# Rope scores of a latent-attention layer summed over 64 rows instead of 128

**Profiler page.** The page is one execution under the profiler, slowest core; times in us unless marked ns, Lnnn a source line. Parts: engine busy times, 40 slices in busy tenths (PEclk is TensorE's granted clock), DMA queues, the critical chain, the costliest instruction groups (busy, mean ns, idle before and its releaser), DMA issues.

```text
span 3628.2 us, 49321 instructions; the slowest of 8 cores (3612.2 to 3628.2 us)
## 1 busy us (share of the span) xinstructions
PE 3319.7 (91%) x17144; PEld 1576.3 (43%) x17144; DVE 1202.0 (33%) x2163; ACT 889.9 (25%) x1700; POOL 348.1 (10%) x627
## 2 busy tenths in 40 slices
PE   7999996777777777789999999999999999999998
PEld 3444443444444444344444444444444444444443
DVE  2334445655665565545411101101221111110114
ACT  2221004656666565612201010100001010010001
POOL 1000001111111111100000000000000000000000
PEclk9999998999999999999999999999999999999999
DMA  9211211000001000153344444445567655544445
GB/s 161 44 23 27 40 27 16 6 7 3 7 5 30 13 14 12 31 140 107 115 76 76 76 77 76 80 76 110 111 122 158 124 112 88 111 76 76 88 88 144
DMA packets 82810, 251.39 MB, mean 69 GB/s; under 512 B 8656, under 2 KB 19024, under 8 KB 80400
## 3 DMA queue, kind: packets, MB, share of 16 engines
q0 software_dynamic: 52784, 178.90, 30.4%
q1 hardware_dynamic: 28640, 65.14, 5.2%
q10 hardware_dynamic: 1152, 4.19, 0.3%
HBM read 393.01 MB, written 33.55 MB: 118 GB/s over the span
## 4 chain that ended last, share of the span: by engine, by line
PE 56%; DVE 1%; DMA 0%; issue 0%; ACT 0%; DVEq 0%; POOL 0%; ACTq 0%; POOLq 0%
PE pF L874 34%; PE pF L897 16%; PE pF L852 6%; DMA h_fm<-ow_l 0%; PE pF L839 0%; DVE bst L1051 0%; DVE OX L1049 0%; DVE OX L1047 0%; PE pF L911 0%; DVE mv L1053 0%; ACT rstd L953 0%; DVE rstd L1058 0%; DVE rstd L1055 0%; ACT L953 0%; ACT OX L956 0%
## 5 line engine op out<-in xcount | busy, mean ns | idle before, releaser
L874 PE MATMUL pF<-OX,fw 128*128 128x512 bf16 x5632 | 1216.2, 379 | 2.4 <-DVE OX L966 1.3
L874 PEld LDWEIGHTS pF<-OX,fw 128*128 128x128 bf16 x5632 | 550.9, 98 | 666.8 <-issue 3.0
L897 PE MATMUL pF<-fw,h_fm 128*128 128x512 bf16 x2656 | 573.6, 379 | 0.0
L1001 DVE SCALAR_TENSOR_TENSOR h_fm<-pF,ups_sb,sil 128x512 bf16<-128x512 f32 x176 | 132.1, 751 | 1053.8 <-PE pF L874 1047.8
L897 PEld LDWEIGHTS pF<-fw,h_fm 128*128 128x128 bf16 x2656 | 259.9, 98 | 313.4
L945 ACT ACTIVATE sil<-pF,gates_sb 128x512 f32<-128x512 f32 x176 | 120.7, 687 | 1055.3 <-PE pF L874 1054.9
L605 ACT ACTIVATE E<-pD,astat 128x1024 bf16<-128x1024 f32 (+7 forms) x384 | 335.7, 874 | 81.1 <-DVE astat L653 61.2
L541 PE MATMUL pM<-Dg,E 128*128 128x128 bf16 x2176 | 216.7, 231 | 112.9 <-ACT PT L593 51.8
L524 PE MATMUL pD<-h_fm,OX 128*128 128x512 bf16 (+3 forms) x640 | 226.1, 353 | 85.4 <-ACT E L605 84.1
L650 DVE TENSOR_REDUCE astat<-pD 128x1 f32<-128x1024 f32 (+7 forms) x256 | 252.8, 988 | 90.8 <-PE pD L529 88.0
L148 PE MATMUL pL<-h_fm,OX 128*128 128x512 bf16 x1024 | 232.8, 388 | 30.1 <-DMA h_fm<-xq 28.8
(11 more groups left out here) (118 smaller groups left out, 2052.7 us busy)
## 6 DMA issues: line engine op xcount, KB each, us to landing
fw<-gate_l POOLq DMA_DIRECT2D x88, 512.0 KB, 5.1
fw<-up_l POOLq DMA_DIRECT2D x88, 512.0 KB, 5.1
fw<-down_q POOLq DMA_DIRECT2D x88, 512.0 KB, 5.0
h_fm<-qb_t POOLq DMA_DIRECT2D x24, 384.0 KB, 4.5
h_fm<-xq POOLq DMA_DIRECT2D x16, 512.0 KB, 13.7
h_fm<-ow_l POOLq DMA_DIRECT2D x16, 512.0 KB, 6.7
x1p<-x SPq DMA_DIRECT2D x8, 1024.0 KB, 6.0
dsb<-x SPq DMA_DIRECT2D x8, 1024.0 KB, 5.8
```

Source lines behind the costliest of these rows:

```text
L874: mm = pe.matmul(P[b][:], ring[n % R][:, d * 128:(d + 1) * 128], OX[:, d * S + c0:d * S + c0 + HT], start=(d == 0), stop=(d == DC - 1))
L897: mm = pe.matmul(P[tc][:], h_fm[:, ii * GT + tc * 128:ii * GT + (tc + 1) * 128], ring[n % R][:, i4 * 512:(i4 + 1) * 512], start=(ii == 0), ...
```

**Timings so far.**

| | before |
|---|---|
| three runs, us | 4056.23, 3631.74, 4060.54 |
| the profiled execution, us | 3629.78 |
| its span on the slowest core, us | 3628.2 |
| TensorE matmul busy | 3319.7 us, 91% |
| VectorE / ScalarE / GpSimd busy | 1202.0 / 889.9 / 348.1 us |
| matmul line 524 (own part of the scores) | 640 matmuls, 226.1 us |
| mean granted TensorE clock, cores 0 to 7 | 0.977 to 0.981 |

**Task.**

```python
k_pe = k_pe_raw.reshape(B, 1, S, ROPE)             # ROPE = 64
q_pe = q_pe * cos + rotate_half(q_pe) * sin
k_pe = k_pe * cos + rotate_half(k_pe) * sin
query = jnp.concatenate([q_nope, q_pe], -1)        # 128 + 64
key_s = jnp.concatenate([k_nope, jnp.broadcast_to(k_pe, (B, H, S, ROPE))], -1)
scores = jnp.einsum('bhqd,bhkd->bhqk', query, key_s) * SCALE
scores = jnp.where(causal[None, None], scores, -jnp.inf)
probs = jax.nn.softmax(scores.astype(jnp.float32), axis=-1)
attn = jnp.einsum('bhqk,bhkd->bhqd', probs, v)
...
return attn @ o_w.T
```

**Modification.** The rope matmul takes only the rows of its head, from queries and keys alike: rows 0 to 63 for heads 0 to 7, rows 64 to 127 for heads 8 to 15. The copy of the keys goes into the free upper half of `kpe_lo`, and `kpe_hi`, its zero fill and the wait for that go. Since `kpe_lo` is now read until the last head, block 4 of the output weights is loaded after attention instead of during head 9.

```diff
-        kpe = [T["kpe_lo"], sb("kpe_hi", [128, S])]
+        kpe = T["kpe_lo"]
...
-                gp.dma_start(out=kpe[1][64:128, :], in_=kpe[0][0:64, :]).then_inc(khi_in, 16)
+                gp.dma_start(out=kpe[64:128, :], in_=kpe[0:64, :]).then_inc(khi_in, 16)
...
-                        for hv in (13, 14, 4):
+                        for hv in (13, 14):
                             load_out(hv)
...
+                    k0 = 64 * (h // 8)
                     if r == 8 * TC:
                         pe.wait_ge(khi_in, 16)
-                        pe.wait_ge(khi_zero, 1)
...
-                        mm = pe.matmul(bank, Qp[:, pch * S + qc * 128:pch * S + (qc + 1) * 128],
-                                       kpe[h // 8][:, c:c + n], start=False, stop=True)
+                        mm = pe.matmul(bank, Qp[k0:k0 + 64, pch * S + qc * 128:pch * S + (qc + 1) * 128],
+                                       kpe[k0:k0 + 64, c:c + n], start=False, stop=True)
...
-                dve.memset(kpe[1][0:64, :], 0.0).then_inc(khi_zero, 1)
...
-        T["ow_early"] = [13, 14, 4, 5, 6, 7, 8, 9, 10, 11, 0, 1, 2, 3]
+        T["ow_early"] = [13, 14, 5, 6, 7, 8, 9, 10, 11, 0, 1, 2, 3]
```

More of the change, by code:

```diff
@@ L375, in attention @@
         (score, mx, negmax, expd, summed, rsum, diag, turned, t_act, t_dve, kprod, k_out, vprod, v_out, pv, o_out,
-         khi_in, khi_zero) = open_sems(
+         khi_in) = open_sems(
             nc, es, "a_score a_mx a_negmax a_expd a_summed a_rsum a_diag a_turned a_t_act a_t_dve a_kprod a_k_out"
-            " a_vprod a_v_out a_pv a_o_out a_khi_in a_khi_zero")
+            " a_vprod a_v_out a_pv a_o_out a_khi_in")
         nseg = [1 if qc < 8 else 2 for qc in range(TC)]
```

**Outcome.** Slower: a run takes 2.3% more time than it did.

The changed kernel took 3714.82 us (median of four runs, 3713.96 to 3718.06); the kernel before beside it took 3631.74 and 3633.76 us. Runs in which the clock of a whole die fell, as in the two near 4058 us, are left out of every comparison. The ratio is 1.0228, 95% interval [1.0215, 1.024]: slower by 82 us.

A forecast was written before the change was run, and what follows sets the result against it. No engine is full in attention; the loop of scores, maximum, exponential and turned rows paces it. 3630 + 6 third load, 0 columns, 0 to -2 fill, a few microseconds for row changes: 3638 us, range 3624 to 3705.

The forecast's parts named there:

- Half the rows save nothing, since the pace is set by 512 columns: Rope matmuls in attention: 640 still stream the same columns, starting 0.22 us after the one before; halving summed rows saves 0.
- The weight load of 0.10 us is hidden as it is: TensorE in attention: the 0.10 us weight load stays hidden, as in the kernel before.
- A few microseconds for going back and forth between 128 and 64 rows: Attention matmuls: some cost of alternating between 128 and 64 rows, put at a few microseconds in the sum.
- strongest rival: Attention: each of 1280 row-count changes waits 0.16 us, 205 us of TensorE, half hidden; about 3735 us; slower by over 2%: 0.17.
- 4 to 7 us for the third load after attention: End of attention: three output-weight loads instead of two; 4 to 7 us more, all exposed as TensorE waits; 6 in the sum.
- The zero fill and its wait: Ahead of the attention stage: both go, under 2 us and probably off the path; 0 to -2 us in the sum.

**Why the prediction was wrong.**

The kernel took 3715 us, 82 us over before, where 3638 was forecast with a range up to 3705. The main cause is that at each step between a matmul over 128 rows and one over 64 nothing is loaded ahead any more: the next matmul and its weight load start 0.32 us after the last matmul's start instead of 0.215, 1280 times in attention. With the 64-row slices alone, everything else as before, the kernel took 80 us more (ratio 1.0222). With the same 1280 steps brought in by added matmuls of one column, and all large ones over 128 rows, it took about 45 us more than with the added matmuls over 128 rows, so about half of the 80 us or more are the steps by themselves; the rest comes only with 64 rows in the large matmuls, and its cause stays open (below).

Point by point:

- "Half the rows save nothing, since the pace is set by 512 columns": right. No stretch got faster; with 96 rows in place of 128 for half of the heads the time was the same (ratio 0.9998); and where two matmuls of 512 columns over 64 rows follow each other, they and one step take 0.54 us, which is twice the 0.215 us of 128 rows and 0.10 for the step.
- "The weight load of 0.10 us is hidden as it is": this step failed. It was read off a trace in which every matmul had 128 rows. In the trace after, the load at a step starts only 0.32 us after the last matmul's start, not with it.
- "A few microseconds for going back and forth between 128 and 64 rows": the term of the sum that failed with it; in the place of these few stand about 80 us. The prediction had named a wait at each change as its strongest rival: the second matmul would start when the first has left the array, 0.16 us later, half of it hidden, 3735 us. The wait came true, its size did not: it was 0.10 us, and the second is listed to start before the first ends. 1280 x 0.10 is 128 us of the 147 us by which TensorE's busy time grew in attention, and 70 us of the 147 were hidden in idle time of TensorE that was there before. Its wait for the exponentials between 600 and 1500 us, for one, fell from 78.2 to 39.6 us:

```profile
PE pD L524 <- ACT E L605: 78.2, 118, 1.6
```

```profile
PE pD L524 <- ACT E L605: 39.6, 61, 1.5
```

  The first line is before, the second after (us, times, longest). For slower by over 2% the prediction had given a chance of 0.17.
- "4 to 7 us for the third load after attention": right. With that load alone the kernel took 6 us more (ratio 1.0018), and TensorE waited 17.5 us for the last block instead of 11.9.
- The zero fill and its wait: off the path, as said; no stretch shows a gain.

What the prediction didn't think of is the clock. The granted clock in attention fell from 0.94 to 0.88; with the two levels of 2.4 and 1.2 GHz that is the lower one for 24% of the stage instead of 12%. With 1280 such changes brought in by one-column matmuls, and all large matmuls over 128 rows, the kernel lost only 45 us against the same kernel with the one-column matmuls over 128 rows (53 if scaled from the 0.18 us that a pair of changes cost there to the 0.21 here), and the clock stayed at 0.93. So of the 80 us, some 45 to 53 are the changes of row count at an unchanged clock, and the other 27 to 35 appear only when the large matmul itself runs over 64 rows; with them goes the lower clock. The split is rough, as the 45 rest on two runs. That this part is due to the clock is inferred, not isolated. The cores of the changed kernel fit it: they go from 3694.2 us at a mean clock of 0.964 to 3716.1 us at 0.958, some 3.6 us for each thousandth, and the mean over the cores was 0.961 where it was 0.976 with the one-column changes. By that, as an estimate, the lower clock could bring over 50 us, more than the part; but a relation between cores does not say which of the two causes the other. Taking rows away did not lower it down to 96 rows: there it was 0.95, as before. Whether long stretches over 64 rows do so by themselves, or only together with the waits, stays open; no run had the one without the other. Nor does the loss go by the number of changes alone: with 768 in place of 1280 and the same 64-row matmuls it was 32 us and not 48, at a clock of 0.90 to 0.91.

**What to carry to other kernels.**

Cutting a matmul's sum from 128 rows to 64 saved no time here, where columns set the pace, and it cost 0.10 us at each step to or from a matmul over 128 rows; a sum over 128 rows with zeros in half of them was the faster one. Where 64 rows must be used, put the matmuls of the same row count next to each other: with two and two instead of one and one, more than half of the loss in attention was gone. And a buffer that is freed early may be worth more than the tile that is saved: keeping the keys in the place of one block of the output weights until the last head cost one exposed load, 6 us.

**What the runs showed of the hardware that was not expected.**

- A matmul over 96 rows follows one over 128 without a gap (0.06 us after 128 columns); one over 64 rows starts 0.15 us after them.
- Waits of about 0.09 us, 1280 in number, did not lower the clock in attention (0.93 to 0.94) while the large matmuls had 128 rows; with every second large one over 64 rows it was 0.87 to 0.90.
- Two matmuls over 64 rows in a row pay the wait once: with one step they take 0.54 us, and both weight loads come within 0.11 us.
- A matmul of one column over 128 rows between two large ones takes 0.03 us of TensorE, and 640 of them cost the kernel about 4 us (ratio 1.0012, with 1 inside its interval).
